# Attention kernel with hand-written step orders for group 0 and for the last two groups, and another owner for the last denominator stores

## What was changed

Group 0 gets its own order, `FIRST_ORDER` (the same steps as `ORDER` in another sequence, but for one score matmul more). Groups 14 and 15 share one order, `LAST_TWO`, in which the projection's steps ("p", half a pair of row blocks each) and the transposition ("x") have places of their own. Before, all of them used `ORDER`, and the projection came after value units 1, 2, 5 and 6 of the last group. The last group's denominators are stored ahead of its numerators, all by SyncE, with a semaphore of their own; before, ScalarE stored those of the last chunk after its last copy. A one-column Silu activation stands ahead of ScalarE's last copy, so that the table is loaded there. On VectorE the additions of pairs 2 and 3 move ahead of the last reciprocals. The number of score banks used by late heads is now worked out from the written order.

```diff
@@ Output
+        self.last_den_stored = [sem(f"last_den_stored{qc}") for qc in range(self.QC)]
...
-                queue.dma_start(self.den[rows, k, cols], sums[qc][32 * h + HD:32 * h + 2 * HD]).then_inc(stored, 16)
+                queue.dma_start(self.den[rows, k, cols], sums[qc][32 * h + HD:32 * h + 2 * HD])\
+                    .then_inc(self.last_den_stored[qc] if g == 2 * self.KVH - 1 else stored, 16)
...
     def last_invert(self, dve, qc, piece):
         if piece == 0:
-            for g in (2 * self.KVH - 2, 2 * self.KVH - 1):
-                self.wait_stored(dve, g, qc)
+            self.wait_stored(dve, 2 * self.KVH - 2, qc)
+            dve.wait_ge(self.last_den_stored[qc], 16 * self.QPK)
...
         dve.wait_ge(self.last_inverted, self.PIECES * (qc + 1))
+        self.wait_stored(dve, 2 * self.KVH - 1, qc)
...
-    def project(self, pe, pair):
+    def project(self, pe, pair, part=None):
...
-        for half in range(2):
+        for half in range(2) if part is None else (part,):
@@ attention_programs
+    FIRST_ORDER = ("ssmdsmsvmsssmmdsmvssmmsssmsmvtmsdm"
+                   "msdmsvmsmssmvsmsmsvmssmsmsvsssmms"
+                   "smsvtmsssmsmvsmssmvmsm")
+    LAST_TWO = ("msdmsmsvsmssmvsdmstmssvsmsmmdssmv"
+                "mssmsmsvsmsdsmsvmssmsvsmssmmssssv"
+                "ssmsvssvtsssppsssssvsssssppssssvv"
+                "sssspppsssspvsssssvvsssssvvxvv")
...
-        for kind in ORDER:
+        for kind in FIRST_ORDER if g == 0 else LAST_TWO if g == LAST - 1 else ORDER:
...
-    PAIR_AFTER = {1: 0, 2: 1, 5: 2, 6: 3}
-    TURN_AFTER = 7
...
@@ VectorE, after the last group
+        output.add(dve, 2, x_biased)
+        output.add(dve, 3, x_biased)
         for piece in range(output.PIECES):
             output.last_invert(dve, 0, piece)
-        output.add(dve, 2, x_biased)
         output.last_split(dve, 0)
-        output.add(dve, 3, x_biased)
         normed.both_parts(dve, 0)
@@ ScalarE, after the last group
+        act.wait_ge(masks_ready, 2)
+        act.activation(warmed[:], causal[:, :1], ACT.Silu)
         take_sums(*ended.pop())
-        act.wait_ge(o_taken, QC * GROUPS)
-        output.store(act, sums, LAST, QC - 1, numerators=False)
@@ SyncE
         def store_sums(g, qc):
             sp.wait_ge(o_taken, QC * g + qc + 1)
-            output.store(sp, sums, g, qc, denominators=(g, qc) != (LAST, QC - 1))
+            if g == LAST:
+                output.store(sp, sums, g, qc, numerators=False)
+                output.store(sp, sums, g, qc, denominators=False)
+            else:
+                output.store(sp, sums, g, qc)
```

More of the change, by code:

```diff
@@ L1132, in stores @@
     def stores(self, g):
-        return sum(2 * self.QPK if self.direct(n) else self.QPK + 1 for n in range(g % 2, g + 1, 2))
+        return sum(self.QPK if n == 2 * self.KVH - 1 else 2 * self.QPK if self.direct(n) else self.QPK + 1 for n in range(g % 2, g + 1, 2))
     def wait_stored(self, engine, g, qc):
@@ L1230, in last_split @@
         dve.tensor_tensor(self.at_lo[:, 1, cols], num, hi.bitcast(F32), ALU.subtract).then_inc(self.last_lo_ready, 1)
-    def project(self, pe, pair):
+    def project(self, pe, pair, part=None):
         b, qc = divmod(pair // 2, self.QC)
-        if pair == 0:
+        if pair == 0 and not part:
             pe.wait_ge(self.wo_lo_ready, 1)
@@ L1239, in project @@
             pe.wait_ge(self.last_lo_ready, qc + 1)
-        if pair >= 2:
+        if pair >= 2 and not part:
             pe.wait_ge(self.y_added, pair - 1)
-        for half in range(2):
+        for half in range(2) if part is None else (part,):
             rows = slice((2 * pair + half) * P, (2 * pair + half + 1) * P)
@@ L1249, in project @@
                     n += 1
-        last.then_inc(self.y_done, 1)
+        if part != 0:
+            last.then_inc(self.y_done, 1)
     def add(self, dve, pair, x_biased):
@@ L1339, in attention_programs @@
     LAST = GROUPS - 1
+    EARLY_PAIRS = 4
     ORDER = ("mmsdsmsmvtmsdsmsmvmmsdssmvmsmsssm"
@@ L1356, in attention_programs @@
     assert FIRST_MAXIMA in FILL_FIRST
+    FIRST_ORDER = ("ssmdsmvmsssmmdsmvssmmsssmsmvtmsdm"
+                   "msdmsvmsmssmvsmsmsvmssmsmsvsssmms"
+                   "smsvtmsssmsmvsmssmvmsm")
+    LAST_TWO = ("msdmsmsvsmssmvsdmstmssvsmsmmdssmv"
+                "mssmsmsvsmsdsmvsmssmsvsmssmmssssv"
+                "ssmsvssvtsssppsssssvsssssppssssvv"
+                "sssspppsssspvsssssvvsssssvvxvv")
+    assert sorted(FIRST_ORDER) == sorted(ORDER) and LAST_TWO.count("p") == 2 * EARLY_PAIRS and LAST_TWO.count("x") == 1
     def steps(g):
-        count = dict.fromkeys("smtvd", 0)
-        for kind in ORDER:
+        if g == LAST:
+            return
+        count = dict.fromkeys("smtvdpx", 0)
+        for kind in FIRST_ORDER if g == 0 else LAST_TWO if g == LAST - 1 else ORDER:
             n = count[kind]
@@ L1376, in steps @@
                     yield kind, n + g * SU
+            elif kind in "px":
+                yield kind, n
             else:
@@ L1426, in attention_programs @@
     bo = sb("bo", [P, x.shape[2]], F32)
+    warmed = sb("warmed", [P, 1], F32)
     t_ps = [ps[:TURNED, :P // 2].bitcast(BF16) for ps in m_ps]
@@ L1466, in attention_programs @@
     SPLIT = {GROUPS // 2 + 3: (0, 1), GROUPS // 2 + 4: (2, 3), GROUPS // 2 + 6: (4, 5)}
-    FIVE_HEADS = range((LAST * SU + AHEAD) * QPK, (LAST * SU + TURN_AFTER + 1) * QPK)
+    RING_END = max(i for i, (kind, _) in enumerate(ALL_STEPS) if kind in "mt")
+    TRANSPOSED_AT = ALL_STEPS.index(("x", 0))
+    FIVE_FROM = max((LAST * SU + AHEAD) * QPK, next(n for kind, n in ALL_STEPS[RING_END:] if kind == "s"))
+    FIVE_HEADS = range(FIVE_FROM, next((n for kind, n in ALL_STEPS[TRANSPOSED_AT:] if kind == "s"), GROUPS * SU * QPK))
     s_all = [*s_ps, *m_spare]
@@ L1481, in attention_programs @@
         last_use[bank], last_user[bank] = i, step
+    SPARE_HEADS = 1 + max(n for n in FIVE_HEADS if S_BANK["s", n] >= S_BANKS)
+    assert last_user[0][0] == "s"
+    OUTSIDE_HEADS = 1 + last_user[0][1]
     def wait_score_bank(pe, step):
@@ L1577, in group @@
                     turn_shift(pe, n)
-                else:
[L1579 to L1587, removed]
+                elif kind == "v":
+                    value_unit(n // SU, n % SU)
+                elif kind == "p":
+                    pair, half = divmod(n, 2)
+                    if n == 0:
+                        pe.wait_ge(m_taken, GROUPS * MU)
+                        pe.wait_ge(shift_t_ready, GROUPS * QC)
+                    elif n == 2:
+                        pe.wait_ge(exp_done, OUTSIDE_HEADS)
+                    output.project(pe, pair, half)
+                else:
+                    pe.wait_ge(exp_done, SPARE_HEADS)
+                    normed.transpose(pe, 0)
         pe.sem_inc(pv_done, len(probs))
@@ L1727, in scalar @@
                 elif kind == "v" and n % SU in CHUNK_LAST:
-                    ended.append((g, CHUNK_LAST.index(n % SU)))
+                    ended.append((n // SU, CHUNK_LAST.index(n % SU)))
+        act.wait_ge(masks_ready, 2)
+        act.activation(warmed[:], causal[:, :1], ACT.Silu)
         take_sums(*ended.pop())
-        act.wait_ge(o_taken, QC * GROUPS)
-        output.store(act, sums, LAST, QC - 1, numerators=False)
     def gpsimd(pool):
@@ L1787, in group @@
                     split_maxima(n // MU, 1)
-                elif kind == "v" and n % SU == STAGE_AT and g < LAST:
-                    pool.wait_ge(pv_done, g * SU + len(probs))
-                    stage_values(g + 1)
+                elif kind == "v" and n % SU == STAGE_AT and n // SU < LAST:
+                    pool.wait_ge(pv_done, n - STAGE_AT + len(probs))
+                    stage_values(n // SU + 1)
         for e in range(2):
@@ L1880, in y_free @@
     def y_free(pe):
-        pe.wait_ge(output.y_added, len(PAIR_AFTER) * B)
+        pe.wait_ge(output.y_added, EARLY_PAIRS * B)
     def project(pe, blk, j):
```

## The program it belongs to

```python
def ffn(x):                      # weights 256 x 1024, 256 x 1024, 1024 x 256
    h = silu(x @ w_gate) * (x @ w_up)
    return sparsify_2to4(h) @ w_down      # the two largest |h| of every four stay

x = x + 0.5 * ffn(layernorm(x))
x = x + attention(layernorm(x))           # rope, causal softmax, out @ Wo + bo
x = x + 0.5 * ffn(layernorm(x))
```

## Baseline

| what | value |
|---|---|
| time, median of 3 | 774.3 us (773.01 to 774.37) |
| the profiled execution's own time | 772.42 us |
| its span | 770.7 us |
| TensorE busy | 736.1 us (96%) |
| VectorE busy | 683.0 us (89%) |
| ScalarE busy | 509.8 us (66%) |
| chain that ended last | TensorE 65%, VectorE 22%, issue 5% |

### One profiled run, no edit

One profiled execution on the slowest core, in us unless ns is written; L12 is line 12 of the kernel. 1 busy time (PEld: TensorE's weight loads), 2 busy tenths in 40 slices (PEclk: granted clock), 3 DMA queues, 4 the chain that ended last, 5 costly groups with the idle time before them and its releaser, 6 DMA issues.

```text
span 770.7 us, 15936 instructions
## 1 busy us (share of the span) xinstructions
PE 736.1 (96%) x5322; PEld 520.4 (68%) x5322; DVE 683.0 (89%) x1985; ACT 509.8 (66%) x1021; POOL 259.3 (34%) x362
## 2 busy tenths in 40 slices
PE   6999999989999999999999999999999999999997
PEld 5787887888775555555555555555555587888876
DVE  5989999987698999999999999999992679989897
ACT  5544443324335999999999999999998634443441
POOL 2143535027732322323322233255254103434330
PEclk9999999999999999999999999999999999999998
DMA  8100000006853222433222434423322000000001
GB/s 316 58 1 0 2 0 1 1 27 234 241 188 73 58 56 53 94 81 77 46 64 58 87 80 130 101 50 80 85 66 51 9 8 1 1 27 1 28 1 55
DMA packets 28018, 49.92 MB, mean 65 GB/s; under 512 B 4896, under 2 KB 13248, under 8 KB 27424
## 3 DMA queue, kind: packets, MB, share of 16 engines
q1 hardware_dynamic: 27872, 48.83, 24.5%
q10 hardware_dynamic: 64, 0.07, 0.0%
HBM read 20.35 MB, written 14.88 MB: 46 GB/s over the span
## 4 chain that ended last, share of the span: by engine, by line
PE 65%; DVE 22%; issue 5%; POOL 4%; ACT 3%; DMA 1%; PEldq 0%; PEld 0%; DVEq 0%; POOLq 0%; ACTq 0%
PE att_o_ps L1563 19%; PE att_s_ps L1547 13%; PE att_m_ps L1506 12%; PE ffn_gate L218 6%; PE ffn_up L218 5%; PE ffn_y_ps L364 5%; DVE ffn_hs L557 3%; DVE ffn_h L599 3%; DVE att_maxima L1636 2%; DVE ffn_xn L181 2%; DVE ffn_rank L543 1%; POOL qkv_turned L913 1%; DVE att_scratch L1633 1%; DVE ffn_pair_max L531 1%; PE att_s_ps L1515 1%
## 5 line engine op out<-in xcount | busy, mean ns | idle before, releaser
L1686 ACT ACTIVATE att_probs<-att_s_ps 128x512 f32<-128x512 f32 x630 | 306.2, 576 | 22.8 <-PE att_s_ps L1547 18.0
L1633 DVE CUSTOM_DVE_ANT_0 att_scratch<-att_m_ps,att_causal 128x384 bf16<-128x384 f32 (+3 forms) x512 | 221.3, 486 | 8.0 <-PE att_m_ps L1506 7.1
L1506 PE MATMUL att_m_ps<-k,q 64*128 64x256 f32 (+3 forms) x768 | 205.3, 362 | 6.2 <-DVE att_maxima L1636 3.2
L1547 PE MATMUL att_s_ps<-q,k 64*128 64x512 f32 (+2 forms) x756 | 204.1, 379 | 1.6 <-ACT att_probs L1686 0.8
L1547 PEld LDWEIGHTS att_s_ps<-q,k 64*128 64x128 f32 x756 | 118.0, 185 | 67.6 <-ACT att_probs L1686 55.5
L1563 PE MATMUL att_o_ps<-att_probs,att_vs 128*32 128x512 f32 (+3 forms) x1536 | 157.7, 498 | 0.9 <-ACT att_sums L1707 0.7
L1506 PEld LDWEIGHTS att_m_ps<-k,q 64*128 64x128 f32 x768 | 120.6, 185 | 52.3 <-DVE att_maxima L1633 22.8
L1738 POOL TENSOR_SCALAR_AFFINE_SELECT att_probs<-att_probs 128x512 f32<-128x512 f32 x128 | 79.0, 634 | 103.3 <-ACT att_probs L1686 103.1
L663 POOL TENSOR_TENSOR ffn_hs_lo<-ffn_hs,ffn_hs_hi 128x512 fp32r<-128x512 f32 x48 | 77.0, 1628 | 106.3 <-ACT ffn_hs_hi L459 106.3
L488 ACT ACTIVATE ffn_a<-ffn_h 128x512 f32<-128x512 f32 x64 | 40.5, 633 | 104.5 <-DVE ffn_h L599 104.5
L1636 DVE TENSOR_REDUCE att_maxima<-att_m_ps 128x1 f32<-128x512 f32 x128 | 86.7, 688 | 8.8 <-PE att_m_ps L1506 7.2
(11 more groups left out here) (145 smaller groups left out, 1394.8 us busy)
## 6 DMA issues: line engine op xcount, KB each, us to landing
q_rows<-qkv_parts SPq DMA_DIRECT2D x16, 512.0 KB, 4.5
q<-q_rows SPq DMA_DIRECT2D x32, 256.0 KB, 4.5
q<-q SPq DMA_DIRECT2D x16, 512.0 KB, 4.3
k<-k_rows SPq DMA_DIRECT2D x16, 160.0 KB, 5.3
k_rows<-qkv_parts SPq DMA_DIRECT2D x8, 256.0 KB, 3.3
k<-k SPq DMA_DIRECT2D x16, 128.0 KB, 4.3
out_num<-att_sums SPq DMA_DIRECT2D x128, 16.0 KB
x<-in_x SPq DMA_DIRECT2D x1, 1536.0 KB, 11.3
```

Of the source, the lines that this page charges most:

```text
L1506: pe.matmul(m_ps[unit_bank(n)][:, COLUMNS[m]], q[g % 2][m_lane, t // TPC, h, t % TPC * P:(t % TPC + 1) * P], k[g % 2][m_lane, keys], start ...
L1547: last = pe.matmul(s_all[S_BANK["s", n]][:, at:at + w], k[g % 2][lane, kb * P:(kb + 1) * P], q[g % 2][lane, qc, h, q0:q0 + w], start=True, ...
L1633: dve.tensor_tensor_reduce(out=scratch[bank][:, at], in0=m_ps[bank][:, at], in1=causal[:, N - n:], scale=1.0, scalar=LOWEST, op0=ALU.add, ...
L1686: act.activation(probs[u % len(probs)][:, h, SPAN[u]], s_all[S_BANK["s", n]][:, SPAN[u]], ACT.Exp, scale=SCALE).then_inc(exp_done, 1)
```

## Measured

Run time went down by 0.79%.

The changed kernel takes 768.26 us (median of 4 runs, 766.51 to 768.78) against 774.34 us: a ratio of 0.9921, 95% interval 0.9900 to 0.9943, or 6.1 us less. The forecast was 770.6 us. The profiled execution took 766.51 us, its span is 764.8 us.

What follows compares the result with a forecast made beforehand. TensorE was taken to set attention's pace, with VectorE and ScalarE close behind. Gains of 1.2 (group 0), 2.0 (last two groups) and 0.5 us (hand-over) sum to 3.7, from 774.3 to 770.6 us, range 768.0 to 773.2.

Steps and rivals of the forecast that it cites:

- The last two groups, counted as 2.0 us: Last two attention groups: 1.5 us of TensorE idle time and 1.4 us of hidden seam scores; 2.0 of 2.9 us counted.
- Group 0, counted as 1.2 us: First 24 us of group 0: closing TensorE's 1.0 us idle and restoring its full clock (1.7 us); 1.2 of 2.7 counted.
- The hand-over of ScalarE, counted as 0.5 us: ScalarE's last copy to first Silu: stores and table load take 4.87 us, at most 1.0 comes back; 0.5 us counted.
- The named way to the other side: Group 0: new sequence starves TensorE, low clock lasts three times as long, 3.4 us more, about 776 us; slower had chance 0.06.

## Review

### Why the prediction was right, and where its sum was short

**The main cause.** The kernel is 6.1 us faster (ratio 0.9921), and about 4.4 us of it come from two parts that act together at the end of attention: a new order for TensorE in the last two groups, and earlier sums for the last group's first chunk (denominators stored first, two additions ahead of the reciprocals). With the old order alone put back the kernel took 773.79 us (1.0002 of the time before), with the old handling of the sums alone 773.05 us (0.9994), with both put back 773.14 us (0.9978; each ratio is against the kernel before on the same chip). Neither gives anything without the other. The new order brings TensorE to the second FFN 4.07 us sooner; VectorE has to copy and split the transposed rows for it, and before that must finish the reciprocals and the split of the first chunk's sums. With the old handling it comes to those rows late: TensorE waits 1.94 and 0.46 us, its granted clock falls, and by the FFN's third product 3.9 us are lost again (75.30 us from group 13's first copy, against 71.44). With the old order, the new handling puts VectorE behind a late projection instead (76.98 us). The other 1.7 us of the gain (0.9978, interval 0.9962 to 0.9994) are still there with both put back. They belong to what was left changed, above all group 0's order and ScalarE's part; how they divide is open.

**The forecast's direction and time** held: 770.6 us was forecast with a range of 768.0 to 773.2, and 768.26 us came, near the range's lower end. In part that was luck: the forecast counted the last two groups' order as a gain of its own, and without the handling of the sums, which had no term, it is none. Its three terms, and the part that had none:

- *The last two groups, counted as 2.0 us of 1.5 us idle time and 1.4 us of hidden scores.* This is the term that was mis-sized: 4.07 us, from 64.06 to 59.99 us between the copy of group 13's first chunk and the FFN. The mechanisms were the right ones: the idle time did go (1.6 us), ScalarE is fed more evenly (its waits at the last two projections were 1.68 and 1.10 us, and none there is over 0.50 now), and the 13 scores that ran alone at the seam of the two groups for 2.79 us were partly paired with the maxima's. The step that failed was to take the other busy time of TensorE as work: the last twelve scores of attention took 2.86 us, of which the records call only 0.59 idle, while ScalarE worked through its last exponentials back to back, and after the change the last nine take 0.83 us. The bound was read from the idle column, and most of this wait did not show there.
- *The first chunk's stores and the additions on VectorE* had no term in the sum at all. They give nothing alone, but without them the order's 4.07 us don't arrive (773.05 us with the old handling of the sums). At the hand-over to the second FFN the forecast followed TensorE and ScalarE, and not VectorE's chain: copy, eight stores, reciprocals, split, transposed rows. The trace of before had it: the reciprocals waited 2.61 us for the stores, and VectorE was free only 0.87 us ahead of the transposed rows, so any gain of TensorE above that needed VectorE to gain as well.
- *Group 0, counted as 1.2 us.* The first stretch is 1.3 us shorter in the trace (33.54 to 32.21 us), but that goes with the clock, which stayed at 1.00. With the usual order put back the kernel took 768.95 us (0.9939, overlapping with 0.9921) and the clock fell; in two of six profiles with the new order it fell too, and then the stretch took 33.6 to 33.7 us. The scores at the head of the order do feed ScalarE sooner (19.66 us of work in the first 24, against 18.29), but the gap that they were to close only came later (0.93 us of TensorE idle from 238 to 270 us, 1.01 before). That the order keeps the clock up is not shown. The 1.7 us that stay with the two main parts put back leave room for it, of which ScalarE's part takes some 0.6.
- *The hand-over of ScalarE, counted as 0.5 us of 4.87 us.* Right: with ScalarE's stores and the late table load put back, the distance to the FFN's third product grows by 0.57 us, and the kernel took 768.35 us (0.9939, within the noise of 0.9921). The second product's matmuls, and not ScalarE, bound it. The Trainium skill, on the page "ScalarE: Activation LUTs", section "What ACT_TABLE_LOAD costs", puts a switch of table at 1283 ns for the load and about 2.66 us with a drain. The trace shows the load at 1.28 us, and the next activation starts 0.01 us after it (608.40 after 607.11 + 1.28); the rest isn't seen here.

**The named way to the other side**, a longer low clock in group 0 for about 776 us, did not happen; the profiles show the fall in either order, with about the same cost. With the other two counts kept, that way would have come to 774.3 + 3.4 - 2.0 - 0.5 = 775.2 us, and not 776.

**How long the stores take** is mostly issue, where several stand in one queue. SyncE spends 2.62 us on four stores, and the reciprocals start 1.45 us after the fourth (601.97 - 600.52); four more in the same queue cost 2.7 us more. The Trainium skill's page "DMA: Bandwidth & Descriptors", section "Issuing engines are not separate DMA queues", calls the time to initiate a DMA "usually small relative to the DMA itself". The trace agrees only in part: one store takes 0.66 us to issue, less than the 1.45 us that follow the last one, but not small beside them, and four in a row take longer than that. So the order in which one queue issues is worth choosing: with the stores of numerators and denominators by turns again, and a wait for all eight, the last stretch took 73.17 us instead of 71.44.

### What to carry to other kernels

When a reordering speeds up the engine that sets the pace, follow what the other engines must have ready at its new, earlier times: here VectorE had 0.87 us of room, and a 4 us gain of TensorE arrived only because its sums were made to come sooner too. Judge such parts by undoing both and each, since undone singly either looks like the whole gain. And look at how long a run of instructions takes per piece, not only at idle time: twelve matmuls that stood behind another engine's work counted as busy for most of their 2.86 us.

### What the runs showed of the hardware that was not expected

TensorE's granted clock fell from the level of 2.4 GHz to that of 1.2 GHz in stretches where TensorE had only waited briefly; one window of 2 us, in the kernel with the old order of groups 14 and 15, shows 0.50. In the kernel with the old handling of the sums it fell after waits of 1.94 and 0.46 us (0.57 and 0.58 in the windows that follow, full-width matmuls 0.63 us instead of 0.39). In the kernel with only the stores put back, waits of 1.17 and 0.46 us at the same place brought no fall. In the first groups of attention it fell in some profiles and not in others under the same order, and cost 1.4 to 1.5 us each time. Elsewhere falls come and go too: near 12 to 20 us of the span in four of the eight profiles, near 748 to 760 us in six. A difference of about 1.5 us between two single profiles of such a kernel can be that alone.

SyncE issues these 16 KB stores at one per 0.66 us (four in 2.62 us), ScalarE at one per 0.90 us (four in 3.59 us).
